# Products of ones on an idle TensorE ahead of the first attention unit, and an earlier place in the queue for the first row of maxima

## The chip, the cores and the metric

One Trainium2 chip, eight cores, each with its own share of the batch. TensorE (PE) multiplies, VectorE (DVE), ScalarE (ACT) and GpSimd (POOL) do the rest, SyncE (SP) issues the transfers. The metric is device microseconds of the slowest core. TensorE's clock has two levels in the profile: a granted clock of 1.00 is 2.4 GHz and one of 0.50 is 1.2 GHz.

## The reference, cut to what matters

The block is a gated cross-attention followed by a gated mixture of experts. Sixteen sequences of 256 tokens and 128 channels attend to 1601 context rows each; a core has two of them.

```
Q = layernorm(x) @ Wq   (16 heads of 64);  K, V = ctx @ Wk, ctx @ Wv   (4 heads of 64, each for 4 of Q)
Q, K = rope(Q), rope(K)
attn = softmax(Q K^T / 8 + rel_pos_bias[|i - j|], masked)
x = x + tanh(g_x) * (attn V) @ Wo
x = x + tanh(g_f) * (top 2 of 8 experts of layernorm(x): gelu(x W1 + b1) W2 + b2)
```

## The kernel before, in words

**Units.** A unit is one sequence and one key head with its four query heads: 8 units a core, each in 13 steps `t` of 128 keys by 1024 query columns. A score tile is the sum of a high product (L810, keys and queries in fp16, with a row for the mask and a row for the maximum) and a low product (L815). ScalarE takes the exponential (L595), DVE adds the bias to the near tiles ahead of it (L1124), GpSimd sums the exponentials, and TensorE multiplies by V (`times_v`, L835, fp32).

**Rows of maxima.** The exponential needs a maximum of each query row. It comes from 32 `chunk` products (L786, 320 to 481 columns of keys with one contracted row beyond the 64 of the head), each reduced by DVE (L1099 with the bias, L1102 without) into `pm`. DVE reduces `pm` once more (L1109), TensorE turns the result (`turn_maxima`, L792), DVE scales it into `mT` (L1116), and SyncE copies `mT` into row `XROW` of Q1 (`max_row`, L331). The high products of a unit wait for that copy (`max_in`). For units 1 to 7 the chunks lie between the steps of the unit before. For unit 0 they stand alone: TensorE runs ahead by the four halves of the score banks `st0` to `st3`, and DVE empties them.

**Ahead of unit 0** the order on TensorE is: seven key rounds (`prep_round(0, r)`, r 0 to 6; a round is 12 products of 256 columns, lines 736 to 738, for rope in DVE at L1067), with the transposes of x (L946) behind round 3; four query rounds (r 7 to 10); two value blocks; the 32 chunks of unit 0 with a value block behind chunks 4, 12, 20 and 28; `turn_maxima(0)`; three rounds of the next pair (banks pa0, pa1, op); the low products of unit 0's first tile, and then its high ones. In step 0 of unit 0 there is one more value block, `values(0, V_FIRST, "mp")`.

**The queue.** SyncE's program is one list in order. A wait in it holds up all that follows. The stretch around the change, in order: key and query copies of pair 0, the second half of wq (L387), four constants (L389: wo 512 KB, gate, b1, b2), `bias_window(1)` (L272, 1536 KB), the context of the second sequence in two parts (L260, 512 and 288.5 KB), `max_row(0)`, and the loop over units. Only `max_row(0)` waits in that stretch, for `mT`. The second sequence's context is first read by ScalarE in unit 1, the constants by `out_proj(0)` in unit 1, the second bias window by the first chunk of unit 1.

Of the kernel before, what the change touches and what calls it, by code (L numbers as in the profile page):

```python
# [56 lines left out]
KROUNDS = (S2 + KC - 1) // KC  # L57
ROUNDS = KROUNDS + G
# [11 lines left out]
PA_STEPS = (2, 2, 2, 2, 4, 4, 4, 4, 4, 4, 0, 0, 0)  # L70
PA_FROM = [sum(PA_STEPS[:t]) for t in range(KT + 1)]
assert PA_FROM[-1] == PA


AHEAD = 3
# [23 lines left out]
def rows(t):  # L99

    return min(128, S2 - t * 128)
# [21 lines left out]
def flamingo_block(nc, x, ctxT, mask, g_x, g_f, wq, wk, wv, wo2, bias_f, bias_far, gateT, w1, b1T, w2, b2,  # L123
# [8 lines left out]
    with ctx:  # L132
        def sb(name, shape, dt=F32):
            return ctx.enter_context(nc.sbuf_tensor(name, shape, dt))

        def ps(name, cols):
            return ctx.enter_context(nc.psum_tensor(name, [128, cols], F32))

        def sem(name):
            return ctx.enter_context(nc.semaphore(name))  # L140
# [18 lines left out]
        ones = sb("ones", [128, 128])  # L159
# [68 lines left out]
        bank = {n: ps(n, 512) for n in ("pa0", "pa1", "op", "mp")}  # L228
        op, mp = bank["op"], bank["mp"]
# [16 lines left out]
        s = {n: sem(n) for n in names}  # L246
# [8 lines left out]
        def _(sp):  # L255
# [11 lines left out]
            def bias_window(v):  # L267

                if v >= 2:
                    sp.wait_ge(s["bias_done"], (NEAR + 1) * (v - 1))  # L270
                h0 = v % HKV * G
                sp.dma_start(WB[v % 2][:, :, :],  # L272
                             bass.AP(tensor=bias_dram.tensor, offset=bias_dram.offset + h0 * BIAS_W,
                                     ap=[[1, 128], [BIAS_W, G], [1, WIN]])).then_inc(wb_in[v % 2], 16)
# [54 lines left out]
            def max_row(v):  # L329
                sp.wait_ge(s["mT_sb"], v + 1)  # L330
                sp.dma_start(Q1[XROW:XROW + 1, v % HKV, :].rearrange("o (a b) -> o a b", b=128), mT[:, :])\  # L331
                  .then_inc(s["max_in"], 16)
# [52 lines left out]
            keys_low(0)  # L385
            queries_low(0)
            sp.dma_start(wq_f[:, 1], wq[:, 1]).then_inc(s["wq1_in"], 16)  # L387
            for dst, src in ((wo_sb[:, :, :], wo2), (gate_sb[:, :], gateT), (b1_sb[:, :], b1T), (b2_sb[:, :], b2)):
                sp.dma_start(dst, src).then_inc(s["const_in"], 16)  # L389
            bias_window(1)  # L390
            context(1, 0)
            context(1, 1)
            max_row(0)
            for u in range(UNITS):
                q = u // 2 + 1
                if u == 0:
# [328 lines left out]
        def _(pe):  # L725
            frees = {}

            def take(bk, *read_out):

                if bk in frees:  # L730
                    pe.wait_ge(*frees[bk])
                frees[bk] = read_out
# [7 lines left out]
            def prep_round(q, r, bk):  # L740

                b, p = divmod(q, 2)
                if ROUNDS * q + r < ROUNDS + AHEAD:
                    take(bk, s["rope_mul"], ROUNDS * q + r + 1)
                else:
                    take(bk, s["rope_add"], ROUNDS * q + r + 1)
                if r < KROUNDS:
                    n, k0 = min(KC, S2 - r * KC), r * KC
                    half = int(k0 >= CTX_PARTS[1][0])
                    pe.wait_ge(s["ctx_hi"], 2 * b + half + 1)  # L750
                    pe.wait_ge(s["ctx_lo"], 2 * b + half + 1)
                    w, m = [wk_hl[:, a, p] for a in range(2)], [ctx_hl[:, a, k0:k0 + n] for a in range(2)]
                else:
                    n, h = M, r - KROUNDS
                    if q == 1:
                        pe.wait_ge(s["wq1_lo"], 1)
                    w, m = [wq_hl[:, a, p, h] for a in range(2)], [xnT[:, a, b * M:(b + 1) * M] for a in range(2)]
                for i in range(2):
                    c = slice(i * PR, i * PR + PR)
                    last = three(bank[bk][:, i * KC:i * KC + n], w[0][:, c], w[1][:, c], m[0], m[1])  # L760
                last.then_inc(s["rope_ps"], 1)

            def values(b, v, bk):

                take(bk, s["v_sb"], VROUNDS * b + v + 1)
                for i, t in enumerate(range(2 * v, min(2 * v + 2, KT))):
                    r, k = rows(t), slice(t * 128, t * 128 + rows(t))
                    last = three(bank[bk][0:r, i * 256:i * 256 + HKV * D], ctx_hl[:, 0, k], ctx_hl[:, 1, k],
                                 wv_hl[:, 0], wv_hl[:, 1])
                last.then_inc(s["v_ps"], 1)  # L770

            def chunk(v, i):
# [4 lines left out]
                if i == 0:  # L777
                    if v:
# [7 lines left out]
                pe.matmul(bank[bk][:, 0:n], Q1[0:MROW + 1, g, hq * 128:(hq + 1) * 128], K1[0:MROW + 1, g, k0:k0 + n],  # L786
                          start=True, stop=True).then_inc(s["pa_ps"], 1)

            def turn_maxima(v):
                take("mp", s["mT_sb"], v + 1)  # L790
                pe.wait_ge(s["pm_red"], v + 1)
                pe.transpose(mp[0:G * QT, 0:128], mred[:, :], ident[:, :]).then_inc(s["mt_ps"], 1)  # L792
# [140 lines left out]
            for r in range(KROUNDS):  # L933
                prep_round(0, r, ring[r % 3])
                if r == 1:

                    pe.wait_ge(s["init_dve"], 1)
                    pe.wait_ge(s["any_up"], 2)
                    take("mp", s["anyb_up"], 1)
                    pe.matmul(mp[:, 0:B], ones[0:B, :], anydiag[:, :], start=True, stop=True).then_inc(s["any_ps"], 1)  # L940
                if r == 3:
                    take("mp", s["xt_lo"], 1)
                    pe.wait_ge(s["xn_up"], 1)
                    pe.wait_ge(s["ident_in"], 16)
                    for j in range(TT):
                        last = pe.transpose(mp[:, j * 128:(j + 1) * 128], xn_first[:, j, :], ident[:, :])  # L946
                    last.then_inc(s["xt_ps"], 1)
            pe.wait_ge(s["xt_hi"], 1)
            pe.wait_ge(s["xt_lo"], 1)
            pe.wait_ge(s["wq_hi"], 1)  # L950
            pe.wait_ge(s["wq_lo"], 1)
            for r in range(KROUNDS, ROUNDS):
                prep_round(0, r, ring[r % 3])

            pe.wait_ge(s["wv_hi"], 1)
            pe.wait_ge(s["wv_lo"], 1)
            for v in range(V_AHEAD):
                values(0, v, ("mp", "op")[v % 2])
            pe.wait_ge(s["init_pool"], 2)
            for i in range(PA):  # L960
                chunk(0, i)
                if i % 8 == 4 and V_AHEAD + i // 8 < V_FIRST:
                    values(0, V_AHEAD + i // 8, ("mp", "op")[(V_AHEAD + i // 8) % 2])
            turn_maxima(0)
            for r in range(AHEAD):
                prep_round(1, r, ring[r])
            first_scores(0)
            for u in range(UNITS):
                following = u + 1 < UNITS
                for t in range(KT):  # L970

                    chunks = list(range(PA_FROM[t], PA_FROM[t + 1])) if following else []
                    if t == KT - 1:
                        times_v(u, t - 1)
                    if t + 1 < KT:

                        for hf in range(2):
                            if hf < len(chunks):
                                chunk(u + 1, chunks[hf])
                            scores(u, t + 1, hf, 1)  # L980
                            if t + 1 < NEAR:
                                scores(u, t + 1, hf, 0)
                        if t + 1 >= NEAR:
                            for hf in range(2):
                                scores(u, t + 1, hf, 0)
                    elif following:
                        first_scores(u + 1)
                    if t == 4 and u:
                        denominator(u - 1)
                    if (u, t) in PREP and at_once(u, t):  # L990
                        prep_round(*PREP[u, t], "mp")
                    for i in chunks[2:]:
                        chunk(u + 1, i)
                    if t == OUT_STEP[u] and u:
                        out_proj(u - 1)
                    if KT * u + t and t < KT - 1:
                        times_v(*last_step(u, t))
                    if t == 10 and following:
                        turn_maxima(u + 1)
                    if (u, t) in PREP and not at_once(u, t):  # L1000
                        prep_round(*PREP[u, t], "mp")
                    if (u, t) == (0, 0):
                        values(0, V_FIRST, "mp")
                    if (u, t) in V_STEPS:
                        values(1, V_STEPS[u, t], "mp")
                    if u == FRONT_UNIT and t == 4:
                        turn_tokens(0)
                    if u == FRONT_UNIT and t == 6:
                        gate_logits(0)
# [440 lines left out]
```

## Time and profile before

| | |
|---|---|
| median of 3 runs | 411.1 us (410.88 to 411.11) |
| the profiled execution | 411.39 us, its slowest core's span 409.6 us |
| spans of the eight cores | 404.5 to 409.6 us |
| TensorE busy in the slowest core | 378.6 us, 92% |
| DVE, POOL, ACT busy | 279.7, 279.0, 194.1 us |

The page's second part shows each engine's busy share in 40 slices of 10.2 us; the line PEclk is the granted clock in tenths. The chain of waits follows the work that ended last back to its start. The windows view gives the busy time of each engine in a stretch and the mean granted clock in it. The timeline lists instructions by start; in brackets stands how long the engine was idle before, and what ended that.

### The profile page before, as it was taken

To read this page: it belongs to the slowest core of one execution; us is meant where nothing else is said; L and a number is where in the kernel's file an instruction comes from. 1 tells how busy PE (TensorE), PEld (TensorE's weight loads), DVE (VectorE), ACT (ScalarE), POOL (GpSimd) and SP (SyncE) were. 2 spreads that over 40 slices of the span, in tenths; PEclk is the share of its full clock that TensorE was granted. 3 is DMA by queue.
4 is the path that set the end of the run, shared out by engine and by line. 5 is a ranking of instruction groups with operands and counts; after the bars stand their busy time and mean duration, and the time that the engine had idled before them with its cause. 6 is when DMAs were issued, how large, how long until landed. Compare 5 with 4: busy or idle time off the path is not lost.

```text
span 409.6 us, 5893 instructions; the slowest of 8 cores (404.5 to 409.6 us)
## 1 busy us (share of the span) xinstructions
PE 378.6 (92%) x2016; PEld 175.0 (43%) x2016; DVE 279.7 (68%) x702; ACT 194.1 (47%) x269; POOL 279.0 (68%) x142
## 2 busy tenths in 40 slices
PE   0568879999999999999999999999999979999997
PEld 0343433432344334443442333233233213589996
DVE  6788778877695969377958786774874817743422
ACT  4263333345533543464426344533644566877541
POOL 9165157987999898768778987998799896220000
PEclk9988589999999999999999999999999989999999
DMA  6857910525400360304005405404101010000000
GB/s 149 238 188 156 279 49 2 156 79 119 154 2 1 80 195 0 80 0 155 0 1 137 140 17 164 154 3 159 46 2 48 4 52 2 2 0 2 14 2 13
DMA packets 13525, 31.17 MB, mean 76 GB/s; under 512 B 2052, under 2 KB 3342, under 8 KB 13496
## 3 DMA queue, kind: packets, MB, share of 16 engines
q1 hardware_dynamic: 13496, 30.80, 25.8%
q8 instruction: 16, 0.26, 0.3%
q14 instruction: 13, 0.11, 0.1%
HBM read 22.72 MB, written 0.33 MB: 56 GB/s over the span
## 4 chain that ended last, share of the span: by engine, by line
PE 84%; DVE 7%; DMA 4%; issue 2%; ACT 2%; SPq 1%; POOL 0%; DVEq 0%; ACTq 0%
PE op L835 25%; PE pa L786 12%; PE st L810 11%; PE st L815 10%; PE pa L925 7%; PE mp L736 3%; DMA arena<-in_rope_k 3%; PE mp L737 2%; PE mp L738 2%; PE mp L851 2%; PE mp L862 2%; PE st L736 2%; PE st L737 1%; PE st L738 1%; PE st L786 1%
## 5 line engine op out<-in xcount | busy, mean ns | idle before, releaser
L467 POOL TENSOR_TENSOR esum<-esum,E 128x1024 f32<-128x1024 f32 (+1 forms) x83 | 195.4, 2354 | 22.0 <-ACT E L595 14.2
L595 ACT ACTIVATE E<-st 128x1024 f32<-128x1024 f32 (+1 forms) x104 | 106.2, 1022 | 156.9 <-PE st L815 80.9
L835 PE MATMUL op<-E,V 128*64 128x512 f32 (+1 forms) x416 | 112.5, 624 | 0.0
L1102 DVE TENSOR_REDUCE pm<-pa 128x1 f32<-128x481 f32 x112 | 68.4, 651 | 10.0 <-PE pa L786 8.6
L810 PE MATMUL st<-Q,K 66*128 66x512 f16 (+1 forms) x208 | 73.7, 383 | 1.5 <-DMA Q<-mT 0.8
L786 PE MATMUL pa<-K,Q 65*128 65x320 f16 x224 | 73.5, 337 | 1.1 <-DVE pm L1099 0.5
L815 PE MATMUL st<-Q,K 128*128 128x512 f16 (+1 forms) x208 | 67.7, 382 | 0.0
L1099 DVE CUSTOM_DVE_ANT_0 junk<-pa,WB 128x320 f32<-128x320 f32 x112 | 50.8, 488 | 22.2 <-PE pa L786 20.8
L1124 DVE SCALAR_TENSOR_TENSOR st<-WB,anyb,st 128x512 f32<-128x512 f32 (+1 forms) x48 | 48.0, 1017 | 15.5 <-PE st L810 14.6
L786 PEld LDWEIGHTS pa<-K,Q 65*128 65x128 f16 x224 | 21.1, 96 | 66.2 <-DVE pm L1099 34.9
L835 PEld LDWEIGHTS op<-E,V 128*64 128x64 f32 (+1 forms) x416 | 21.4, 136 | 34.4 <-issue 29.4
L649 ACT ACTIVATE arena<-st,b_sb 128x256 f32<-128x256 f32 x64 | 25.1, 474 | 15.8 <-PE st L738 15.8
L925 PE MATMUL pa<-arena 128*128 128x128 f32 x256 | 30.9, 275 | 0.0
L462 POOL TENSOR_TENSOR esum<-E 128x1024 f32<-128x1024 f32 x8 | 18.9, 2362 | 17.5 <-ACT E L595 17.5
L810 PEld LDWEIGHTS st<-Q,K 66*128 66x128 f16 (+1 forms) x208 | 19.8, 100 | 23.6 <-ACT E L595 10.4
L925 PEld LDWEIGHTS pa<-arena 128*128 128x128 f32 x256 | 29.7, 192 | 0.1
L815 PEld LDWEIGHTS st<-Q,K 128*128 128x128 f16 (+1 forms) x208 | 20.1, 99 | 22.1 <-issue 5.4
L1272 DVE SCALAR_TENSOR_TENSOR X<-pa,wsel,X 128x128 f32<-128x128 f32 x32 | 9.7, 344 | 27.4 <-PE pa L925 27.4
L450 POOL TENSOR_TENSOR arena<-arena 128x256 f32<-128x256 f32 (+1 forms) x14 | 10.0, 724 | 13.1 <-DVE arena L1067 12.9
L736 PE MATMUL pa<-arena 128*128 128x256 f16 (+1 forms) x14 | 4.8, 353 | 14.4 <-DVE arena L1045 13.1
L736 PE MATMUL mp<-arena 128*128 128x256 f16 (+2 forms) x56 | 15.2, 277 | 2.8 <-issue 1.3
L736 PE MATMUL st<-xnT,arena 128*128 128x256 f16 x64 | 17.5, 273 | 0.0
(160 smaller groups left out, 481.7 us busy)
## 6 DMA issues: line engine op xcount, KB each, us to landing
WB<-bias_rel SPq DMA_DIRECT2D x8, 1536.0 KB, 7.3
K<-arena SPq DMA_DIRECT2D x23, 200.1 KB, 3.6
Q<-arena SPq DMA_DIRECT2D x23, 128.0 KB, 2.3
stage<-in_w SPq DMA_DIRECT2D x4, 512.0 KB, 3.7
arena<-in_w SPq DMA_DIRECT2D x4, 512.0 KB, 5.4
arena<-in_ctxT SPq DMA_DIRECT2D x2, 512.0 KB, 9.5
arena<-in_rope_k SPq DMA_DIRECT2D x2, 512.0 KB, 12.2
stage<-in_wq SPq DMA_DIRECT2D x2, 512.0 KB, 11.1
```

What stands on the lines that cost most here:

```text
L467: pool.tensor_tensor(acc[0:r], acc[0:r], E[0:r, n % ERING, :], ALU.add).then_inc(s["sum_up"], 1)
L595: act.activation(E[0:r, n % ERING, :], stp[n % 2][0:r, :], ACT.Exp).then_inc(s["e_up"], 1)
L649: act.activation(hid[n % HBUF][:, c * M:(c + 1) * M], stp[n % 2][:, c * M:(c + 1) * M], ACT.Gelu, bias=b1_sb[:, e * HC + c:e * HC + c + 1] ...
L736: pe.matmul(o, ah, bh, start=True, stop=False)
L786: pe.matmul(bank[bk][:, 0:n], Q1[0:MROW + 1, g, hq * 128:(hq + 1) * 128], K1[0:MROW + 1, g, k0:k0 + n], start=True, stop=True).then_inc(s[ ...
L810: last = pe.matmul(o, K1[0:XROW + 1, g, k], Q1[0:XROW + 1, g, cols], start=first, stop=not first)
L815: last = pe.matmul(o, K2[:, g, k], Q2[:, g, cols], start=first, stop=not first)
L835: last = pe.matmul(op[hf * D:hf * D + D, :], V[0:r, b, t, g * D:(g + 1) * D], E[0:r, n % ERING, hf * 512:hf * 512 + 512], start=(t == 0), ...
L925: last = pe.matmul(bank[bk][:, j * 128:(j + 1) * 128], hid[n % HBUF][:, t], W2[:, w], start=(c == 0), stop=(c == HC - 1))
L1099: dve.tensor_tensor_reduce(junk[:, i % 2, 0:n], src, WB[v % 2][:, j, a:a + n], 1.0, -3.0e38, ALU.add, ALU.max, pm[:, hq, c:c + 1]).then_in ...
L1102: dve.tensor_reduce(pm[:, hq, c:c + 1], src, AX.X, ALU.max).then_inc(s["pa_max"], 1)
L1124: dve.scalar_tensor_tensor(p3, WB[u % 2][:, j0:j0 + nj, t * 128:t * 128 + w], anyb[:, b:b + 1], p3, ALU.mult, ALU.add).then_inc(s["bias_do ...
```

## The change

Seven places get products of `ones` by `ones` (fp32, 128 x 128 by 128 columns) that nobody reads: 7 behind key round 5, 3 behind key round 6, 4 behind the query rounds, 1 behind each odd chunk of unit 0 (16 in all), 3 behind the last chunk, 2 behind the turning of the maxima, 4 ahead of the value block in step 0 of unit 0. That is 39 products. They write banks that are free at that point; for two of them TensorE gets a wait: ahead of chunk 0 for DVE to have read all rounds of pair 0 (`rope_mul`), and ahead of the four in step 0 for DVE to have read the three rounds of pair 1. In SyncE's list `bias_window(1)` and `max_row(0)` go ahead of the four constants and the two context parts.

```diff
+FILLERS = {"round 5": 7, "round 6": 3, "queries": 4, "chunk": 1, "maxima": 3, "turned": 2, "values": 4}
@@ SyncE
             sp.dma_start(wq_f[:, 1], wq[:, 1]).then_inc(s["wq1_in"], 16)
+            bias_window(1)
+            max_row(0)
             for dst, src in ((wo_sb[:, :, :], wo2), (gate_sb[:, :], gateT), (b1_sb[:, :], b1T), (b2_sb[:, :], b2)):
                 sp.dma_start(dst, src).then_inc(s["const_in"], 16)
-            bias_window(1)
             context(1, 0)
             context(1, 1)
-            max_row(0)
@@ TensorE
+            def filler(place, bk):
+                for _ in range(FILLERS[place]):
+                    pe.matmul(bank[bk][:, 0:128], ones[:, :], ones[:, :], start=True, stop=True)
...
+                if r == KROUNDS - 2:
+                    filler("round 5", "st0")
+            filler("round 6", "st1")
...
             for r in range(KROUNDS, ROUNDS):
                 prep_round(0, r, ring[r % 3])
+            filler("queries", "st2")
...
+            pe.wait_ge(s["rope_mul"], ROUNDS)
             for i in range(PA):
                 chunk(0, i)
                 if i % 8 == 4 and V_AHEAD + i // 8 < V_FIRST:
                     values(0, V_AHEAD + i // 8, ("mp", "op")[(V_AHEAD + i // 8) % 2])
+                elif i % 2:
+                    filler("chunk", "pa0")
+            filler("maxima", "pa0")
             turn_maxima(0)
+            filler("turned", "pa0")
...
                     if (u, t) == (0, 0):
+                        pe.wait_ge(s["rope_mul"], ROUNDS + AHEAD)
+                        filler("values", "op")
                         values(0, V_FIRST, "mp")
```

## Rows read from the trace of the kernel before

**Rows 1.** Page, granted clock of TensorE in 40 slices of 10.2 us.

```profile
PEclk9988589999999999999999999999999989999999
```

**Rows 2.** Windows, core 0: busy PE, PEld, DVE, ACT, POOL; clock; DMA share; GB/s.

```profile
36.00:38.00 2.00, 1.75 (x11) 0.89 (x10) 2.00 (x7) 0.40 (x1) 0.29 (x1) 1.00 0.94 220
...
42.00:44.00 2.00, 1.99 (x8) 0.66 (x5) 1.68 (x6) 0.60 (x1) 0.00 (x0) 0.50 1.02 166
...
50.00:52.00 2.00, 2.00 (x12) 1.39 (x10) 0.69 (x1) 0.00 (x0) 2.00 (x1) 0.50 1.04 415
```

**Rows 3.** Timeline, core 0: first query round, first chunk, DVE's first chunk.

```profile
24.59 0.27 PE L736 MATMUL pa<-xnT,arena 128*128 128x256 f16 x1 [0.89 <-DVE xnT L1171]
...
31.65 0.84 PE L786 MATMUL st<-K,Q 65*128 65x320 f16 x4
...
32.14 0.49 DVE L1099 CUSTOM_DVE_ANT_0 junk<-st,WB 128x320 f32<-128x320 f32 x1 [1.02 <-issue]
```

**Rows 4.** Timeline, core 1: first query round and first chunk.

```profile
21.89 0.27 PE L736 MATMUL pa<-xnT,arena 128*128 128x256 f16 x1 [0.89 <-DVE xnT L1171]
...
28.08 0.84 PE L786 MATMUL st<-K,Q 65*128 65x320 f16 x4
```

**Rows 5.** Timeline, core 0, DVE: chunk 4, chunk 8, and the reduction behind chunk 31.

```profile
34.10 0.48 DVE L1099 CUSTOM_DVE_ANT_0 junk<-st,WB 128x320 f32<-128x320 f32 x1
...
36.05 0.48 DVE L1099 CUSTOM_DVE_ANT_0 junk<-st,WB 128x320 f32<-128x320 f32 x1
...
48.70 0.19 DVE L1109 TENSOR_REDUCE mred<-pm 128x8 f32<-128x32 f32 x1
```

**Rows 6.** Timeline, core 0: three rounds, low products, last rope product, first bias.

```profile
49.20 0.42 PE L736 MATMUL pa<-arena 128*128 128x256 f16 x1
...
52.63 0.59 PE L815 MATMUL st<-Q,K 128*128 128x512 f16 x2
52.90 0.69 DVE L1067 TENSOR_TENSOR arena<-op,arena 128x512 f32<-128x512 f32 x1
...
54.45 1.41 DVE L1124 SCALAR_TENSOR_TENSOR st<-WB,anyb,st 128x512 f32<-128x512 f32 x2 [0.80 <-PE st L810]
```

**Rows 7.** Chain of waits, core 0: the copy of the first row of maxima.

```profile
49.81 4.17 DMA Q<-mT
```

**Rows 8.** DMA issues by line, core 0: a small copy; KB, median us to landing.

```profile
far<-in_bias_far SPq DMA_DIRECT2D x1, 0.1 KB, 1.7
```

**Rows 9.** Timeline, core 0: sixteen fp32 records of 128 columns, and the next product.

```profile
398.03 1.95 PE L925 MATMUL pa<-arena 128*128 128x128 f32 x16
...
399.82 0.27 PE L736 MATMUL st<-xnT,arena 128*128 128x256 f16 x1
```

**Rows 10.** Timeline, core 0: the first product behind step 0 of unit 0.

```profile
59.26 0.39 PE L736 MATMUL mp<-arena 128*128 128x256 f16 x1 [1.03 <-ACT V L577]
```

**Rows 11.** Timeline, core 0, ACT: first exponentials of unit 0 and of unit 1.

```profile
55.90 1.02 ACT L595 ACTIVATE E<-st 128x1024 f32<-128x1024 f32 x1 [6.04 <-DVE st L1124]
...
95.68 1.02 ACT L595 ACTIVATE E<-st 128x1024 f32<-128x1024 f32 x1 [3.05 <-DVE st L1124]
```

**Rows 12.** Timeline, core 1, ACT: the same two.

```profile
52.31 1.02 ACT L595 ACTIVATE E<-st 128x1024 f32<-128x1024 f32 x1 [6.47 <-DVE st L1124]
...
90.58 1.02 ACT L595 ACTIVATE E<-st 128x1024 f32<-128x1024 f32 x1 [3.05 <-DVE st L1124]
```

**Rows 13.** Timeline, core 0: TensorE's longest idle time in unit 7.

```profile
331.79 0.46 PE L871 MATMUL mp<-ident,arena 128*128 128x128 f32 x2 [2.55 <-ACT rden L611]
```

**Rows 14.** Timeline, core 5, ACT: first exponential of unit 7, first gelu.

```profile
316.22 1.02 ACT L595 ACTIVATE E<-st 128x1024 f32<-128x1024 f32 x1 [3.94 <-DVE st L1124]
...
349.04 1.57 ACT L649 ACTIVATE arena<-st,b_sb 128x256 f32<-128x256 f32 x4 [0.21 <-PE st L738]
```

**Rows 15.** Timeline, core 7, ACT: the same two.

```profile
316.40 1.02 ACT L595 ACTIVATE E<-st 128x1024 f32<-128x1024 f32 x1 [3.94 <-DVE st L1124]
...
346.10 1.57 ACT L649 ACTIVATE arena<-st,b_sb 128x256 f32<-128x256 f32 x4 [0.21 <-PE st L738]
```

## Prediction, made before the changed kernel ran

> **What bounds the kernel now.** I read the spans of the cores first, then the page's slices of granted clock, the windows view over the front of core 0 (the slowest), the chain of waits, and the timeline of each stretch that the change touches, in cores 0, 1, 5 and 7. The slices are at the full clock nearly throughout: lowest in the fifth, lower in the third, fourth and sixth, and once more late [rows 1]. The fifth lies wholly ahead of unit 0's first exponential. The windows show what TensorE did before the fall: 1.75 us busy in 36 to 38 at 1.00; it fell behind that, stayed at 0.50 through the chunks although then 1.99 of 2 us were busy, and was still there in 50 to 52 [rows 2]. By that view's clock column core 0 was at half clock at about 25 to 28, 38.5 to 52 and 59 to 62.4 us.
>
> From unit 1 on, the cores tell the rest. Core 1 has its first exponential 3.59 us ahead of core 0, and unit 1's first 5.10 us ahead [rows 11, 12]; it ends 5.1 us ahead (404.5 against 409.6 us). So what the front gains arrives at the end in full, and the added 1.5 us is unit 0 alone: 39.78 us in core 0, which has that third half-clock stretch, and 38.27 us in core 1, which has none there.
>
> **What a product of ones costs.** Sixteen fp32 records of 128 columns take 399.82 - 398.03 = 1.79 us, 0.112 us each, and such a product is two records [rows 9]: 0.224 us at the full clock, 0.45 us at half. All 39 are 8.7 us of TensorE. They cost nothing where TensorE would have waited, so place by place:
> - Behind key rounds 5 and 6, 1.57 and 0.67 us. The query rounds waited 0.89 us for the low part of x and start at 24.59 us [rows 3]. TensorE's gap ahead of round 6 is 1.3 us by its timeline, so round 6 slips by about 0.3 us, and the first query round by 0.1 us. DVE reads that round only at 26.21 us: covered. Without cover it would be 0.1 to 0.3 us.
> - Behind the query rounds, 0.90 us, ahead of value blocks that wait for DVE's low part of wv. In core 1 that wait was 1.7 us: covered.
> - In the chunks, 0.45 us for each four. At the full clock TensorE needs 0.67 us for the four (1601 columns), 0.33 us for half a value block and 0.45 us for the ones, 1.45 us against DVE's 1.95 us (36.05 - 34.10) [rows 5]. DVE stays the bound, and TensorE is four banks ahead. The wait for all rope products of pair 0 ends with DVE's last one, which stands ahead of the low part of wv for which TensorE waits anyhow: nothing.
> - Behind the last chunk, 0.67 us, while DVE has still several chunks to reduce: nothing. Behind the turning, 0.45 us, on the path (below).
> - In step 0 of unit 0, 0.90 us ahead of a value block. TensorE then waited until 59.26 us for ScalarE to empty that block, 1.03 us [rows 10]. The two score tiles between move by some 0.6 us, but DVE takes the tile at 58.92 us, behind two chunks: covered, at worst 0.4 us. The wait on pair 1's three rope products is over by then (DVE ends them at 53.6 us).
>
> **What they buy, if the clock stays up.** Three terms on the path to unit 0's first exponential of core 0.
> 1. From the first query round to the first chunk: 7.06 us in core 0, which was at half clock for most of it [rows 3], and 6.19 us in core 1, which was not [rows 4]. Gain 0.87 us, less 0.1 us for the slip.
> 2. The chunks. DVE takes 48.70 - 32.14 = 16.56 us [rows 3, 5]. At 1.95 us for four, as at the full clock, 32 take 15.6 us. Gain 0.95 us.
> 3. From the last reduction (48.70) to the first bias (54.45), 5.75 us [rows 5, 6]. The turning takes 0.5 us (to 49.20), the ones 0.45, the three rounds 18 pairs of products at 0.11 us each, 1.98 (at half clock 3.43, 49.20 to 52.63), the low products 0.44: the high ones can start at 3.4 us. The copy of the maxima is issued 1.11 us behind the reduction (49.81 - 48.70). It took 4.17 us [rows 7] behind 1536 KB of bias and 800 KB of context; a small copy on a quiet queue took 1.7 us [rows 8]. With the bias alone ahead of it, issued some 9 us earlier, I take 2.0 us: it lands at 3.1 us, no longer last. Last is DVE, which must read the third round (ready at about 3.1 us, 0.69 us long, then 0.14 us for the gates): the bias starts at 4.0 us. Gain 1.75 us. Ends: 4.17 us again gives 5.3 + 0.4 = 5.7 us, no gain in this term; 1.7 us changes nothing.
>
> The Trainium skill, "DMA: Bandwidth & Descriptors", section "Anatomy of one DMA", has a fixed cost of about 2.0 us for a copy; by that estimate the landing is the one I took, and the loaded row shows more than twice as much.
>
> Sum ahead of unit 0: 0.77 + 0.95 + 1.75 = 3.5 us. Unit 0 without its half-clock stretch: 1.5 us [rows 11, 12]. Together 5.0 us.
>
> **The late stretch.** In unit 7 TensorE waits 2.55 us behind other engines [rows 13], and the clock falls around it, differently by core. From unit 7's first exponential to the first gelu it is 32.82 us in core 5 [rows 14], 29.70 us in core 7, which kept the full clock [rows 15], and 31.3 us in core 0 (319.30 to 350.63 in its timeline). The change puts nothing there but moves that wait by 5 us, so any of the three may come: 0 as now, -1.6 or +1.5 us. With eight cores and the slowest counting I take 0.
>
> **The time.** 409.6 - 5.0 = 404.6 us of span, plus the 1.8 us around it (411.39 - 409.6) is 406.4 us; the median of the runs stands 0.3 us below the profiled execution, so 406.1 us. I say 406.2.
>
> The moved queue entries: constants and context are now issued behind the wait for the maxima, near 49 us instead of 38.5 and 41.4 us. All are read in unit 1, past 90 us: 40 us of cover. The bias window comes 2.4 us earlier. Behind the wait stand also the first copies of unit 0's loop, whose own condition came only at about 66 us: nothing.
>
> **Rivals.**
> - A. The clock does not follow the ones (it falls for another reason, or these products do not count). Then the chunks are bound by TensorE at half clock, as 1.99 of 2 us show [rows 2], and each of the some 10 products in that part adds 0.45 us, 4.5 us, from the first fall on. Behind the turning another 0.9 us stands against the 0.8 us that the earlier copy gives at most there (high products waited 0.80 us). It comes to 411.4 + 4.6 - 0.3 = 415.7 us, slower. Against it: the rises all came behind densely busy stretches, and the falls behind looser ones. The Trainium skill, "TensorE: Matmul & The Clock Gate", section "Why this matters for your kernels", asks only that long idle gaps be avoided. By that rule the fall behind 36 to 38, where gaps are 0.3 us, is not from want of work, and this rival would hold; the row, with a fall after 1.75 busy us in 2, speaks for want of density instead. Chance 0.07.
> - B. One half-clock stretch stays in the slowest core (ones too few at one place), or the late one grows. A stretch in unit 0 is 1.5 us by the cores, one among the chunks 0.5 to 1.5 us with the ones in it, the late one 1.5 us: 407.2 to 409.2 us. Chance 0.22.
> - C. The late stretch vanishes in the slowest cores too: 406.2 - 1.6 = 404.6 us. Chance 0.12.
> - D. The front is freed but the copy of the maxima or unit 0 waits for something else (the bias window still landing at 48 us), so that terms 1 and 3 shrink: 409.2 to 410.5 us. Against it: the bands between cores pass on in full. Chance 0.04.
> - E. Nothing that can be measured comes of it: 411.1 us. Chance 0.03.
> - The forecast, 405.3 to 407.2 us: 0.52.
>
> **Chances and range.** Of this kernel 0.2% (0.8 us) is about what a measurement can tell from no change. Faster: forecast, B, C, D, 0.90; same 0.03; slower 0.07. The range takes forecast, C and most of B: 404.4 to 408.8 us, leaving out about 0.17.
>
> **What would show it.** Right: in all cores full clock from the first rise on until unit 7; DVE's chunks 1.95 us for four throughout; the last reduction at about 47 us in the slowest core; bias 4.0 us behind it; unit 0 in 38.3 us. Wrong: a 0.50 window between 25 and 62 us; DVE idle between chunks; high products waiting for `Q<-mT`; or a late stretch of two lengths in the core that started last.

## The result, and the profile after

The changed kernel takes 406.4 us (median of 4, 405.85 to 406.91) against 411.1 us: a ratio of 0.9871, 95% interval 0.9836 to 0.9906. A second set of runs gave 0.9870 (0.9834 to 0.9906). The forecast was 406.2 us. The profiled execution's slowest core is now core 2 with a span of 404.6 us, the span that the sum gave; the parts of that sum did not all come out as argued, and the experiments show where.

The page of the changed kernel, its span and the granted clock in 40 slices; it answers to [rows 1]:

```profile
span 404.6 us, 6050 instructions; the slowest of 8 cores (401.8 to 404.6 us)
...
PEclk9999999999999999999999999999999969999999
```

The dips in slices 3 to 6 are gone. The late one is deeper, 6 instead of 8; this is core 2, and [rows 1] shows core 0. The windows view of core 2, same columns as [rows 2]:

```profile
36.00:38.00 2.00, 1.84 (x9) 0.94 (x8) 2.00 (x8) 0.21 (x1) 0.00 (x0) 1.00 1.30 177
...
40.00:42.00 2.00, 1.75 (x10) 0.95 (x10) 2.00 (x7) 0.12 (x1) 0.00 (x0) 1.00 1.19 135
42.00:44.00 2.00, 2.00 (x15) 1.51 (x16) 2.00 (x7) 0.58 (x2) 0.00 (x0) 1.00 0.74 268
...
50.00:52.00 2.00, 2.00 (x17) 1.64 (x15) 2.00 (x7) 0.90 (x1) 0.57 (x1) 1.00 0.47 96
```

The timeline of core 2, from the first query round to the first exponential of unit 1. L739 is the round's product, L789 the chunk, L795 the products of ones, L1118 DVE's chunk, L1128 the last reduction, L334 the copy of the maxima, L818 the high products, L1143 the bias, L598 the exponential. It answers to [rows 3, 5, 6, 11]:

```profile
22.94 0.27 PE L739 MATMUL pa<-xnT,arena 128*128 128x256 f16 x1
...
29.14 0.44 PE L789 MATMUL st<-K,Q 65*128 65x320 f16 x2
...
30.13 0.49 DVE L1118 CUSTOM_DVE_ANT_0 junk<-st,WB 128x320 f32<-128x320 f32 x1 [1.53 <-PE st L789]
...
45.87 0.19 DVE L1128 TENSOR_REDUCE mred<-pm 128x8 f32<-128x32 f32 x1
...
46.31 0.61 PE L795 MATMUL pa<-ones 128*128 128x128 f32 x4
...
46.88 0.73 SPq L334 DMA_DIRECT2D Q<-mT  x1
...
49.16 0.60 PE L818 MATMUL st<-Q,K 66*128 66x512 f16 x2
...
49.67 1.40 DVE L1143 SCALAR_TENSOR_TENSOR st<-WB,anyb,st 128x512 f32<-128x512 f32 x2
...
51.10 1.02 ACT L598 ACTIVATE E<-st 128x1024 f32<-128x1024 f32 x1 [5.05 <-DVE st L1143]
...
89.38 1.02 ACT L598 ACTIVATE E<-st 128x1024 f32<-128x1024 f32 x1 [3.05 <-DVE st L1143]
```

First query round to first chunk is 6.20 us (29.14 - 22.94), DVE's chunks 15.74 us (45.87 - 30.13), last reduction to bias 3.80 us, unit 0 38.28 us. The high products stand right behind the low ones, with no wait for the copy. The last part holds the surprise. The timeline of core 2 in unit 7:

```profile
325.46 0.69 PE L879 MATMUL mp<-ident,arena 128*128 128x128 f32 x2 [2.55 <-ACT rden L614]
...
327.78 1.98 PE L843 MATMUL op<-E,V 128*64 128x512 f32 x4
...
331.51 1.19 PE L843 MATMUL op<-E,V 128*64 128x512 f32 x4
```

The wait of 2.55 us is the one of [rows 13]. The clock fell at 325.0 us, near the wait's end, and this core stayed at half clock until 331.8 us, twice as long as core 0, which takes 31.33 us through unit 7: four records of the V product take 1.98 us at 327.78, and 1.19 us again at 331.51. From unit 7's first exponential to the first gelu it takes 32.65 us.

### The profile page after: what moved, and what is told of

Its sections match the earlier page's. It is cut to its first block, busy times and chain, and to the rows that moved or that the text cites. A ratio compares the mean times of both kernels' runs of the same rounds, so it can differ in the third digit from the quotient of the medians.

```text
span 404.6 us, 6050 instructions; the slowest of 8 cores (401.8 to 404.6 us)
## 1 busy us (share of the span) xinstructions
PE 379.5 (94%) x2094; PEld 182.3 (45%) x2094; DVE 279.2 (69%) x702; ACT 194.2 (48%) x269; POOL 279.2 (69%) x142
## 3 DMA queue, kind: packets, MB, share of 16 engines
HBM read 22.72 MB, written 0.33 MB: 57 GB/s over the span
## 4 chain that ended last, share of the span: by engine, by line
PE 82%; DVE 8%; DMA 3%; issue 2%; ACT 2%; SPq 1%; POOL 0%; DVEq 0%; ACTq 0%
PE op L843 25%; PE pa L789 12%; PE st L818 11%; PE st L823 11%; PE pa L933 7%; DMA stage<-in_wq 3%; PE mp L739 3%; PE mp L859 2%; PE mp L741 2%; PE mp L740 2%; DVE pm L1121 2%; PE mp L870 2%; DVE junk L1118 2%; PE st L739 2%; PE st L740 2%
## 5 line engine op out<-in xcount | busy, mean ns | idle before, releaser
L598 ACT ACTIVATE E<-st 128x1024 f32<-128x1024 f32 (+1 forms) x104 | 106.3, 1023 | 155.6 <-PE st L823 81.9
L818 PE MATMUL st<-Q,K 66*128 66x512 f16 (+1 forms) x208 | 74.1, 385 | 0.5 <-ACT E L598 0.5
L789 PE MATMUL pa<-K,Q 65*128 65x320 f16 x224 | 73.5, 337 | 0.8 <-issue 0.4
L823 PE MATMUL st<-Q,K 128*128 128x512 f16 (+1 forms) x208 | 68.2, 384 | 0.0
L1118 DVE CUSTOM_DVE_ANT_0 junk<-pa,WB 128x320 f32<-128x320 f32 x112 | 50.8, 488 | 21.3 <-PE pa L789 19.8
L1143 DVE SCALAR_TENSOR_TENSOR st<-WB,anyb,st 128x512 f32<-128x512 f32 (+1 forms) x48 | 48.0, 1016 | 14.7 <-PE st L818 13.8
L789 PEld LDWEIGHTS pa<-K,Q 65*128 65x128 f16 x224 | 21.1, 96 | 65.0 <-DVE pm L1118 34.4
L823 PEld LDWEIGHTS st<-Q,K 128*128 128x128 f16 (+1 forms) x208 | 20.3, 100 | 22.4 <-issue 6.0
L465 POOL TENSOR_TENSOR esum<-E 128x1024 f32<-128x1024 f32 x8 | 18.9, 2364 | 16.4 <-ACT E L598 16.4
L818 PEld LDWEIGHTS st<-Q,K 66*128 66x128 f16 (+1 forms) x208 | 19.9, 100 | 22.4 <-ACT E L598 10.2
L933 PEld LDWEIGHTS pa<-arena 128*128 128x128 f32 x256 | 29.7, 192 | 0.1
L739 PE MATMUL st<-xnT,arena 128*128 128x256 f16 x64 | 17.5, 273 | 0.0
L740 PE MATMUL st<-xnT,arena 128*128 128x256 f16 x64 | 17.4, 272 | 0.0
L741 PE MATMUL st<-xnT,arena 128*128 128x256 f16 x64 | 17.4, 272 | 0.0
```

The source lines that it names most:

```text
L598: act.activation(E[0:r, n % ERING, :], stp[n % 2][0:r, :], ACT.Exp).then_inc(s["e_up"], 1)
L739: pe.matmul(o, ah, bh, start=True, stop=False)
L740: pe.matmul(o, al, bh, start=False, stop=False)
L818: last = pe.matmul(o, K1[0:XROW + 1, g, k], Q1[0:XROW + 1, g, cols], start=first, stop=not first)
L823: last = pe.matmul(o, K2[:, g, k], Q2[:, g, cols], start=first, stop=not first)
L933: last = pe.matmul(bank[bk][:, j * 128:(j + 1) * 128], hid[n % HBUF][:, t], W2[:, w], start=(c == 0), stop=(c == HC - 1))
```

## The experiments

Each ratio is to runs of the kernel before in the same set. The columns in the middle are of the profiled execution's slowest core, from its timeline, in us: first query round to first chunk; DVE's chunks; last reduction to first bias; unit 0; unit 7's first exponential to the first gelu.

| kernel | ratio (95% interval) | query | chunks | to bias | unit 0 | unit 7 | span |
|---|---|---|---|---|---|---|---|
| before | 1 | 7.06 | 16.56 | 5.75 | 39.78 | 31.33 | 409.6 |
| after | 0.9871 (0.9836 to 0.9906) | 6.20 | 15.74 | 3.80 | 38.28 | 32.65 | 404.6 |
| row_only | 0.9961 (0.9942 to 0.9980) | 7.16 | 16.97 | 5.25 | 38.28 | 32.73 | 408.4 |
| ones_only | 0.9994 (0.9976 to 1.0011) | 6.19 | 15.74 | 8.49 | 40.15 | 31.30 | 410.5 |
| tiny_ones | 1.0016 (0.9991 to 1.0040) | 7.02 | 19.83 | 6.08 | 38.28 | 32.73 | 411.7 |
| no_chunk_ones | 0.9954 (0.9926 to 0.9983) | 8.07 | 17.37 | 5.26 | 38.29 | 29.70 | 406.9 |
| no_values_ones | 0.9881 (0.9866 to 0.9897) | 6.76 | 15.74 | 3.79 | 38.28 | 31.32 | 405.3 |
| no_early_ones | 0.9861 (0.9838 to 0.9883) | 7.07 | 15.75 | 3.80 | 38.28 | 31.29 | 405.2 |
| row_behind_constants | 0.9889 (0.9847 to 0.9931) | 7.87 | 16.45 | 3.80 | 38.28 | 31.29 | 405.2 |
| late_ones | 0.9824 (0.9796 to 0.9852) | 6.19 | 15.74 | 3.80 | 38.28 | 29.70 | 401.9 |
| lean_ones | 0.9847 (0.9822 to 0.9873) | 6.19 | 15.74 | 4.02 | 39.86 | 29.70 | 403.3 |
| late_again | 0.9833 (0.9796 to 0.9870) | 7.16 | 15.75 | 3.79 | 38.28 | 29.70 | 402.7 |
| late_no_turned | 0.9817 (0.9782 to 0.9851) | 8.00 | 15.74 | 3.37 | 38.28 | 29.70 | 402.6 |

The theory going in: each half-clock stretch costs what the forecast gave it, the ones in it remove it, and the copy of the maxima is worth 0.8 us by itself. The rivals: the copy is the bulk; or TensorE only has to have instructions, whatever their size.

### The copy alone: row_only

```diff
-FILLERS = {"round 5": 7, "round 6": 3, "queries": 4, "chunk": 1, "maxima": 3, "turned": 2, "values": 4}
+FILLERS = {"round 5": 0, "round 6": 0, "queries": 0, "chunk": 0, "maxima": 0, "turned": 0, "values": 0}
```

> The earlier place of the copy of the maxima alone, no product of ones anywhere. Theory (the clock is most of the gain): granted clock as in the kernel before, 0.50 from about 38 to 52 us; the three rounds still take 3.4 us, so only the 0.8 us go for which the high products waited behind the low ones; 410.3 us (409.8 to 410.8). Rival (the 4.2 us copy was the bulk of the gain and the clock is a side show): 2 us or more, 409.0 us or less. Rival (the copy's gain only counts together with the faster rounds): 411.1 us.

Measured: a ratio of 0.9961, 1.6 us of 411.1 (0.8 to 2.4). The clock ahead of unit 0 is as expected. From the windows view of core 0:

```profile
42.00:44.00 2.00, 1.99 (x6) 0.46 (x4) 1.88 (x5) 0.27 (x1) 0.00 (x0) 0.50 1.06 206
...
54.00:56.00 2.00, 1.42 (x9) 0.64 (x7) 2.00 (x7) 1.02 (x1) 0.18 (x1) 1.00 0.78 180
...
56.00:58.00 2.00, 1.12 (x5) 0.29 (x3) 2.00 (x4) 1.19 (x2) 0.00 (x1) 1.00 0.46 169
```

The gain is twice the 0.8 us expected, and unit 0 says why: it is 38.27 to 38.29 us in all eight cores, where before the change four had 39.8. No product of ones stands in it. So the queue's order alone took the third half-clock stretch away in this profile. That it did so by ending the wait for the maxima is argued: in the kernel before, cores 0, 2, 4 and 6 have the stretch and had waited 0.31 to 0.87 us for the copy; core 7 had waited 0.30 us and has none, and the three cores that had not waited have none.

### The ones alone: ones_only

```diff
-            bias_window(1)
-            max_row(0)
             for dst, src in (...):
                 sp.dma_start(dst, src).then_inc(s["const_in"], 16)
+            bias_window(1)
             context(1, 0)
             context(1, 1)
+            max_row(0)
```

> All 39 products of ones, SyncE's list as before (constants, bias window, context, then the copy of the maxima). Theory: full clock to unit 7 as after the change; the last reduction at 44.3 to 47 us as there; but the copy again takes some 4 us from its issue, so the high products start about 5.2 us behind the last reduction instead of 3.3 us: 1.9 us lost of the 4.7, 408.3 us (407.8 to 409.5; more than 1.9 if the queue has as much ahead of the copy, since it is now asked for earlier). Rival (ones alone carry the change): 406.4 us.

Measured: 0.9994 (0.9976 to 1.0011), where 408.3 us, a ratio of 0.993, had been expected. All 39 products, and nothing gained. The slowest core, 7, by its timeline, where the low products (L823) are followed by the high ones (L818):

```profile
46.48 0.19 DVE L1128 TENSOR_REDUCE mred<-pm 128x8 f32<-128x32 f32 x1
...
49.34 0.59 PE L823 MATMUL st<-Q,K 128*128 128x512 f16 x2
...
54.33 1.04 PE L818 MATMUL st<-Q,K 66*128 66x512 f16 x2 [4.39 <-DMA Q<-mT]
```

and by its chain of waits and windows:

```profile
47.49 6.79 DMA Q<-mT
```

```profile
50.00:52.00 2.00, 0.00 (x0) 0.00 (x0) 0.36 (x2) 0.00 (x0) 1.17 (x2) 1.00 0.88 327
52.00:54.00 2.00, 0.00 (x0) 0.00 (x0) 0.00 (x0) 0.00 (x0) 0.00 (x0) 0.95 0.24 86
54.00:56.00 2.00, 1.67 (x5) 0.73 (x6) 1.03 (x2) 0.00 (x0) 0.00 (x0) 0.50 0.00 0
```

The chunks are as fast as after the change and the copy is issued 2.3 us earlier than in [rows 7] (47.49 against 49.81), but it takes 6.79 us instead of 4.17, and the high products start at 54.33 us, against 54.0 us before; over the eight cores they start at 51.0 to 54.3 us, against 50.4 to 54.0. The copy lands when the 2.8 MB issued ahead of it are through: the transfer rate falls from 327 to 86 GB/s and then to 0 just there. TensorE stands still for 4.39 us, the clock falls at the end of that, and unit 0 takes 39.0 to 40.4 us over the eight cores. What the ones won ahead is waited out behind them, and the fall takes the rest.

### One of the queue's entries back ahead: row_behind_constants

```diff
-            bias_window(1)
-            max_row(0)
             for dst, src in (...):
                 sp.dma_start(dst, src).then_inc(s["const_in"], 16)
+            bias_window(1)
+            max_row(0)
```

> The changed kernel with the four constants back ahead of the bias window and the copy of the maxima; only the two context parts stay behind it. Theory (the copy lands when all that was issued ahead of it has landed: 533 KB more here, some 2 us at the 250 GB/s of that stretch): high products 2.5 to 4 us behind the copy's issue instead of 2.3, so 0 to 1.7 us slower than the changed kernel, and unit 0 in 38.28 us in most cores. Rival (only the context in front of it hurts): as the changed kernel in every core. Rival (any of the entries ahead of it costs the whole 3 us that ones_only lost): 410 us.

Measured 0.9889 (0.9847 to 0.9931); 407.1 us against 406.0 us for the changed kernel in the same set of runs, which the intervals do not separate. The timelines do: last reduction to bias is 4.1 to 5.0 us in five cores and 3.8 us in three, the slowest among them. Unit 0 is 38.3 us in all. So the constants ahead of the copy cost at most 1.2 us on that way; the rest of what ones_only lost there (7.0 to 8.5 us against 3.8) comes with the context. The 7.87 and 16.45 us of the slowest core in the table are another matter: TensorE waited 1.53 us there ahead of its first chunk for the row of the mask, `K<-mask_bias`, and then had half clock at 32.2 to 35.6 us among the chunks, with all 39 products in place. So the ones do not keep the clock up in every core.

### Streams of 8 columns: tiny_ones

```diff
-                    pe.matmul(bank[bk][:, 0:128], ones[:, :], ones[:, :], start=True, stop=True)
+                    pe.matmul(bank[bk][:, 0:8], ones[:, :], ones[:, 0:8], start=True, stop=True)
```

> As after the change, but each product of ones streams 8 columns instead of 128; same places, same number, same weight loads. Theory (the clock follows how densely TensorE streams, not whether it has instructions): clock at 0.50 again over most of 38 to 52 us and in some cores in unit 0; 410.3 us (409.8 to 411.5), as the copy alone. Rival (it is enough that TensorE is never without an instruction for long, however small): full clock throughout, 406.4 us or 0.3 us less, as the ones behind the turned maxima take less time.

Measured 1.0016 (0.9991 to 1.0040), where 410.3 us, a ratio of 0.998, had been expected: no gain, with the copy early and 39 products in place. In every core the clock falls among the chunks or ahead of them; in core 1, the slowest, it is at half from 28 to 56 us. In core 3 it fell at 34.3 us. That core's windows ahead of the fall, and then windows and timeline of core 1:

```profile
30.00:32.00 2.00, 1.79 (x12) 1.12 (x10) 2.00 (x8) 0.60 (x1) 2.00 (x2) 1.00 1.00 243
32.00:34.00 2.00, 1.75 (x13) 1.35 (x14) 2.00 (x7) 0.00 (x0) 0.73 (x1) 1.00 1.00 234
```

```profile
36.00:38.00 2.00, 2.00 (x10) 1.37 (x10) 2.00 (x7) 0.00 (x0) 0.00 (x0) 0.50 1.06 216
...
44.00:46.00 2.00, 2.00 (x9) 1.44 (x8) 2.00 (x7) 0.13 (x1) 0.00 (x0) 0.50 0.97 204
```

```profile
44.20 0.73 PEld L795 LDWEIGHTS pa<-ones 128*128 128x128 f32 x2 [0.25 <-issue]
44.60 0.43 PE L795 MATMUL pa<-ones 128*128 128x8 f32 x2
```

At the full clock the view calls TensorE busy for 1.79 and 1.75 of 2 us, and the clock falls; the changed kernel shows 1.75 us at 40 to 42 us and keeps it. At half clock the view calls it busy for all of 2.00 us, and the clock does not rise. So the busy time of the view does not tell whether the clock stays up; with the same number of products at the same places, their width changed the outcome. It is not the whole rule: core 6 kept the full clock through most of the chunks, until 44.1 us, and took 15.74 us for them. At half clock the small products with their weight loads (0.43 and 0.73 us for one) slow the chunks of core 1 to 19.83 us: TensorE has become their bound. Six other cores take 16.4 to 17.4 us. This is the mechanism of the forecast's slower rival, with 3.3 us more for the chunks of the slowest core than before the change (19.83 against 16.56).

### Leaving out one group of ones at a time

```diff
no_chunk_ones:   "chunk": 1, "maxima": 3   ->  "chunk": 0, "maxima": 0
no_values_ones:  "values": 4               ->  "values": 0
no_early_ones:   "round 5": 7, "round 6": 3, "queries": 4  ->  0, 0, 0
```

> As after the change, without the 16 ones between the chunks and the 3 behind the last. Theory (each half-clock stretch is answered by the ones that stand in it): 0.50 again from the middle of the chunks to about 51 us, DVE's chunks 16.6 to 17.0 us instead of 15.74, the three rounds 3.4 us instead of 2.0, bias about 5.2 us behind the last reduction instead of 3.8; no half clock ahead of the chunks, unit 0 in 38.3 us. 2.3 us slower than after the change, 408.7 us (407.8 to 409.5). Rival (the 14 ones ahead of the chunks would have been enough): 406.4 us.

> As after the change, without the four ones in step 0 of unit 0. The step of the prediction: they take away the half-clock stretch of unit 0, so it comes back and unit 0 takes 39.8 us in some cores: 1.5 us slower, 407.9 us. Theory formed from the copy alone (no ones, and unit 0 in 38.3 us in all eight cores): it is the wait for the maxima, gone with the earlier copy, that let the clock fall in unit 0; then full clock there, unit 0 in 38.28 us, 406.4 us (405.9 to 406.9).

> As after the change, without the 14 ones ahead of the chunks. Theory: a half-clock stretch at some place in 23 to 32 us in most cores, as before the change; up to 0.9 us between the first query round and the first chunk in the cores where it meets the query rounds, nothing behind that: 407.2 us (406.4 to 407.5). Rival (the ones at rounds 5 and 6 delay as much as the clock saves): 406.4 us.

The chunks' ones carry most. Without them the ratio is 0.9954: 3.4 us more than after the change ((0.9954 - 0.9871) x 411.1, each ratio within some 1.3 us), where 2.3 were expected. In the profiles, chunks and the way to the bias together are 2.9 us longer in the mean of the eight cores. The spans differ by 2.3 us, with unit 7 2.95 us shorter, which the edit does not explain, and with 1.87 us more in the column "query", where the slowest core waited 1.72 us for `K<-mask_bias`. In the slowest core:

```profile
48.00:50.00 2.00, 0.58 (x3) 0.12 (x2) 1.73 (x5) 1.97 (x3) 0.00 (x0) 0.50 0.04 15
...
50.00:52.00 2.00, 2.00 (x11) 1.63 (x11) 0.34 (x1) 0.09 (x1) 1.83 (x1) 0.50 0.00 0
```

Half clock lasts into the three rounds, and DVE, 0.34 us busy of 2 us, waits for them: that is the 5.26 us to the bias. In this core the fall came early enough, at 32.6 us, to slow the first chunks too, 17.37 us.

The four ones in step 0 of unit 0 do nothing by themselves: 0.9881 (0.9866 to 0.9897) without them, against 0.9871, and unit 0 in 38.28 us in all eight cores. The step of the forecast that let the ones take the 1.5 us of unit 0 away is refuted.

The 14 early ones cannot be seen in the total (0.9861, 0.9838 to 0.9883) although they work: without them six cores have half clock at 23 to 36 us, and the way from the query rounds to the first chunk is 7.0 to 7.9 us in seven cores and 6.2 us in one, against 5.5 to 6.5 us in all after the change. In that profile four cores happened to pass unit 7 in 29.7 us and none took more than 31.3, which hides about the same. The same way takes up to 8.0 us in single cores of a run that has all the early ones and the full clock there. The timelines of late_no_turned say what else lengthens it, TensorE's first chunk in core 5 and DVE's in core 7:

```profile
30.93 0.43 PE L789 MATMUL st<-K,Q 65*128 65x320 f16 x2 [1.66 <-DMA K<-mask_bias]
```

```profile
30.46 0.49 DVE L1119 CUSTOM_DVE_ANT_0 junk<-st,WB 128x320 f32<-128x320 f32 x1 [2.81 <-DMA WB<-bias_rel]
```

The row of the mask and the first bias window, both issued at 17.5 to 21.3 us in the same queue, can land later than the first chunk wants them. In the kernel before no core waited for either by its timeline. Core 7 then had half clock from 31.7 to 35.1 us, with the ones in place. What the early ones are worth in the total stays open.

### Ones where the late wait is: late_ones, lean_ones, late_again, late_no_turned

```diff
-FILLERS = {..., "values": 4}
+FILLERS = {..., "values": 4, "tokens": 10}
...
                     if u == FRONT_UNIT and t == 4:
+                        filler("tokens", "pa0")
                         turn_tokens(0)
```

> As after the change, and ten more products of ones in unit 7 ahead of the turning of the second block's tokens, where TensorE waits 2.55 us (10 x 0.224 = 2.24 us). Theory (the half-clock stretch of unit 7 comes from that wait and costs 1.6 us in most cores, 3.1 us in the core where it is twice as long): full clock in unit 7 in all cores, 29.7 us from its first exponential to the first gelu instead of 31.3 to 32.9; 403.9 us (403.3 to 404.8). Rival (the wait itself is the cost and the clock behind it is covered): 406.4 us. Slower if the ones push the turning back: at most 0.3 us more than now.

> The changed kernel once more, as the standard for the three below: a ratio of 0.987 to 0.989 to the kernel before; the slowest core's half-clock stretch in unit 7 there again, of one length or two.

> The kernel with ten more ones in unit 7 (late_ones) once more, beside the changed one: 29.70 us from unit 7's first exponential to the first gelu in all cores; 1.6 to 3.1 us faster than the changed kernel, a ratio to it of 0.993 to 0.996.

Measured: 0.9824 (0.9796 to 0.9852), and in a set beside the changed kernel 0.9833 against 0.9870, medians of 404.4 and 406.0 us. The changed kernel had its late stretch again, of both lengths (31.3 us in six cores, 32.7 and 32.8 in two). In all 16 core profiles of the two runs the way through unit 7 is 29.70 or 29.71 us. The timeline and the windows of late_again's slowest core, 3:

```profile
323.90 2.50 PE L795 MATMUL pa<-ones 128*128 128x128 f32 x20
326.52 0.44 PE L879 MATMUL mp<-ident,arena 128*128 128x128 f32 x2
...
327.76 1.08 PE L843 MATMUL op<-E,V 128*64 128x512 f32 x4
```

```profile
324.00:326.00 2.00, 2.00 (x18) 2.00 (x19) 0.01 (x1) 1.96 (x3) 1.86 (x2) 1.00 0.00 0
...
328.00:330.00 2.00, 2.00 (x10) 0.51 (x8) 0.42 (x1) 1.93 (x5) 1.88 (x3) 1.00 0.00 0
```

Twenty records fill the 2.55 us, the V product is back at 1.08 us for four records, and TensorE is at 1.00 from its first rise to the last microseconds. What could be won at that wait was its clock, 1.6 or 3.1 us; the wait itself is still there, filled.

Then the two groups that the front seemed not to need:

```diff
lean_ones:       "turned": 2, "values": 4, "tokens": 10  ->  "turned": 0, "values": 0, "tokens": 10
late_no_turned:  "turned": 2, "values": 4, "tokens": 10  ->  "turned": 0, "values": 4, "tokens": 10
```

> The kernel with ten ones in unit 7, without the two behind the turned maxima and the four in step 0 of unit 0. Theory: the two stand on the path (0.45 us of the 3.79 from the last reduction to the first bias) and neither is needed for the clock: bias 3.35 us behind the reduction, unit 0 in 38.28 us, 0.45 us faster than with them, 404.2 us against 404.7. Rival (without them the clock falls around the first step of unit 0): unit 0 in 39 to 40 us, 405.5 us or more.

> late_ones without the two ones behind the turned maxima, the four in step 0 of unit 0 kept. Theory (either of these two groups is enough to keep the clock in unit 0, and without both it falls in some cores): unit 0 in 38.28 us in all cores, bias 3.36 us behind the last reduction unless the copy of the maxima is last, 0.3 us faster than late_ones. Rival (the two are the ones that matter there): unit 0 in 39.8 us in some cores, 0.5 us or more slower than late_ones.

Without both (0.9847, 0.9822 to 0.9873, which the intervals do not separate from late_ones), the rival's mechanism came true. Three of eight cores, 3, 4 and 5, are at half clock again in unit 0 and take 39.8 or 39.9 us for it. Core 3:

```profile
52.00:54.00 2.00, 1.25 (x5) 0.41 (x5) 2.00 (x3) 1.01 (x2) 0.00 (x0) 1.00 0.93 309
54.00:56.00 2.00, 1.49 (x8) 0.85 (x10) 1.69 (x3) 0.97 (x3) 1.65 (x1) 0.72 0.23 76
56.00:58.00 2.00, 2.00 (x6) 0.28 (x3) 0.95 (x3) 0.51 (x1) 1.86 (x2) 0.50 0.00 0
```

The wait for the maxima does not sort these cores: of the three, core 3 had waited 0.58 us and the other two not at all, and core 2, which had waited 0.80 us, kept 38.28 us.

With the four in step 0 kept and only the two behind the maxima gone, unit 0 is 38.3 us in all cores and the bias 3.36 to 3.38 us behind the last reduction, 0.43 us sooner. That is the fastest kernel of the study, 404.2 us and 0.9817 (0.9782 to 0.9851). Against late_again's 404.4 us the 0.3 us cannot be told from noise in the total. Both beat the changed kernel of the same set: its six runs took 405.7 to 407.5 us, those of late_no_turned 403.1 to 404.5, and five of the six of late_again 404.0 to 404.7, the sixth 406.6.

## Why the prediction came out, point by point

**The total and the side** were right: 406.4 us for 406.2. The mechanism in the main was right too: full clock from the first rise to unit 7, in all eight cores of both profiles. The exactness is luck in part: two steps below failed, and the late stretch offset an early start. In the mean of the eight cores the span fell by 4.5 us, from 407.6 to 403.1.

**Query rounds to first chunk.** Forecast 0.87 us less 0.1; measured 7.06 to 6.20 us in the slowest cores, 0.86, and 6.19 in core 0. The slip of the first query round, put at 0.1 us, is larger in a core that was not late: core 1 went from 21.89 us to 22.72 us, since ten ones fill a shorter gap there, and it still had its first chunk at 28.24 us against 28.08. Not foreseen: in core 2 DVE began its first chunk 0.99 us behind TensorE's, 0.48 in most cores. DVE waits there for that product and for the first bias window alone, so I put the other 0.5 us on the window's landing. In core 2 that is argued; in core 6, where the distance is 0.85 us, the timeline names the window:

```profile
31.15 0.49 DVE L1118 CUSTOM_DVE_ANT_0 junk<-st,WB 128x320 f32<-128x320 f32 x1 [1.39 <-DMA WB<-bias_rel]
```

**Chunks.** Forecast 15.6 us, measured 15.74 or 15.75 in all eight cores: a gain of 0.82 us for 0.95.

**Last reduction to bias.** Forecast 4.0 us, measured 3.79 to 3.80 in all eight cores; in the changed kernel's second profile it is 3.94 to 4.37 in four, where the high products waited for the copy. It took 2.46 to 2.89 us there, for 2.0 in the forecast, and was last. The fixed cost of about 2.0 us that the forecast cites from the Trainium skill, "DMA: Bandwidth & Descriptors", section "Anatomy of one DMA", is stated there for copies that GpSimd issues; this one is SyncE's. A round of products is six of 256 columns by the timeline and the kernel, and not twelve as said above; the 18 products of the sum are three such rounds, and its 1.98 us stands.

**The failed step: one price for the copy.** The forecast took the loaded copy at 4.17 us from its issue and said that this, kept, would leave the term without gain, 5.7 us. ones_only has 7.0 to 8.5 us there. The copy's time is no duration. It lands when the queue ahead of it is through, so with the ones alone it lands about where it did and everything won by then is lost. The two halves of the change do not add: 1.6 us by the copy, nothing by the ones, 5.3 us (1 - 0.9871) by both.

**The second failed step: unit 0's 1.5 us.** The forecast put it among what the ones buy. Without the four in step 0 it stays (no_values_ones), and the copy alone brings it (row_only). In the kernel before, the stretch goes with a wait of 0.31 us or more for the maxima, but that is not the whole cause: with the copy early and both small groups of ones gone (lean_ones) the clock falls again in three cores, two of which had not waited, while with no ones at all (row_only) it falls in none. Either small group is enough to prevent it, in one profile of eight cores each. Why row_only, with neither, does without them stays open.

**The late stretch, taken at 0.** In the slowest core it was 32.65 us instead of 31.3, 1.3 us worse, and that core reached unit 0 earlier than core 0 was reckoned to, at 51.10 us instead of 52.4 (55.90 - 3.5), as its query rounds began at 22.94 us and not at 24.69. The two misses went opposite ways, and the span fits partly by that luck. Core 6, which reached unit 0 last, at 52.13 us, and had 31.30 us in unit 7, ended at 404.4 us: there the sum holds to 0.3 us, with errors of some tenths in single terms that offset each other.

**Rival A** (the clock does not follow the ones) fell. Its rule, as the Trainium skill's page "TensorE: Matmul & The Clock Gate", section "Why this matters for your kernels", words it, is to avoid long idle gaps. By the traces that is not enough: in core 0 before the change the clock fell at 38.6 us, though from the first chunk on no gap was over 0.3 us; and in core 3 of tiny_ones it fell behind 1.79 and 1.75 busy us of 2. The same page's section "A second HAM failure mode: psum-queue depth-cycling" tells of short idle times between groups of products that make the clock swing, and the falls behind 1.75 busy us of 2 [rows 2] agree with it. The busy time alone does not sort the cases: the changed kernel has 1.75 of 2 us too, at 40 to 42 us, and keeps the clock.

**Rival B** priced a half-clock stretch among the chunks at 0.5 to 1.5 us, with the ones in it. Three cores of later runs show one: the chunks take 16.45 us (row_behind_constants), 16.30 (no_early_ones) and 15.96 (late_no_turned) instead of 15.74, so 0.2 to 0.7 us. Without the chunks' ones 3.4 us are lost by the ratios: the stretch does not end with the chunks (17.37 us instead of 15.74) but lasts through the three rounds, where 1.5 us more lie on the path (5.26 against 3.80).

## What to carry to other kernels

Read the granted clock beside the busy time, and read it per core: where TensorE waits for others in short, regular gaps, products that nobody reads can pay for themselves, but only if nothing late stands behind them. A transfer in a shared queue has a landing time set by what is ahead of it, not a duration to be added; before making the work ahead of it faster, ask whether its landing moves. When a change has two parts, try each alone: here one gave 0.4%, the other nothing, and both 1.3%. The kept clock was seen in most cores and not in all, so look at every core of more than one profile.

## What was not expected of the hardware

- A TensorE that the profile shows as busy all the time can stay at 1.2 GHz: with products of 8 columns and full weight loads it was 2.00 us busy of 2 at 0.50 from 36 to 54 us in one core (tiny_ones, core 1).
- A wait of 2.55 us in unit 7 costs nothing, 1.6 us or 3.1 us in different cores of one execution (29.70, 31.3 and 32.8 us through the same work, kernel before), by how long the clock is at half around it; in the core with 29.70 us it did not fall. Filling it gives 29.70 us in every core.
- Idle time can cost more than itself: behind the 4.39 us of waiting in ones_only unit 0 took 40.15 us instead of 38.28.
